# Three closing stages in one program, and the attention's own slots scaled and transposed instead of multiplied by diagonals

## The diff under test

In the attention, the two spread matrices made from the identity go. For each of the four sums, ScalarE scales slot 0 by its weight, VectorE multiplies slot 1 by its weight and adds it, and TensorE transposes the result into the bank of sums. Only the one-hot slot is still multiplied by a spread matrix, into the same bank.

The three last stages (iterations, polynomial layer, experts) become streams of one block in `finish`, with shared PSUM banks. VectorE adds, takes statistics and normalises by quads and pairs of quads as the last iterations end; the polynomial layer is written out for its 32 tiles, without the copies of zeros, prepares the next quad within the current one and stores every quad. The first quad of the last stage is gathered tile by tile with a semaphore for each tile, and summed and measured tile by tile. Weights of the iterated layer are loaded during the attention, those of the polynomial layer in `ffn_weights`, and those of the experts at the start of `finish`. The diff is cut to its core; what is left out moves the old code into the new functions.

```diff
...
+            wt, ln_w, ln_b, b_row = k.ffn_in
+            for to, of in ((wt, "ffn_wt"), (ln_w, "ln_w"), (ln_b, "ln_b"), (b_row, "ffn_b")):
+                sp.dma_start(to[:, :], d[of]).then_inc(k.ffn_loaded, 16)
...
             def put_sums(t):
                 act.wait_ge(summed, t + 1)
                 nc.scalar.activation(sums_t[:, :], bank_s[:, :], ACT.Copy).then_inc(put_s, 1)
+                if t + 1 < TILES:
+                    scale(t + 1, range(2, 4))
                 act.wait_ge(supported, t + 1)
                 nc.scalar.activation(support[:, :], bank_h[:, 0:C], ACT.Copy, scale=1.0 / HEADS).then_inc(put_u, 1)
 
+            def scale(t, heads):
+
+                act.wait_ge(weighted, t // QUAD + 1)
+                wait_from(act, summed, t - 1)
+                for h in heads:
+                    nc.scalar.activation(direct[t % 2][:, h, :], k.g[:, t, 0, 0:C], ACT.Copy,
+                                         scale=weight[(t // QUAD) % 2][:, t % QUAD, 0, h:h + 1]).then_inc(scaled, 1)
...
-            def spread_one(t, n):
-
-                if n == 0 and t >= 2:
-                    dve_.wait_ge(summed, t - 1)
-                one_hot = k.hot[:, t, :] if n == 2 else k.ident[:, :]
-                w = weight[(t // QUAD) % 2][:, t % QUAD, n, :]
-                nc.vector.tensor_tensor(spread[t % 2][:, n, :, :],
-                                        one_hot.rearrange("p (o c) -> p o c", o=1).broadcast_to([P, 1 + HEADS, C]),
+            def spread_edges(t):
+
+                wait_from(dve_, summed, t - 1)
+                w = weight[(t // QUAD) % 2][:, t % QUAD, 2, :]
+                nc.vector.tensor_tensor(spread[t % 2][:, :, :],
+                                        k.hot[:, t, :].rearrange("p (o c) -> p o c", o=1).broadcast_to([P, 1 + HEADS, C]),
                                         w.rearrange("p (h o) -> p h o", o=1).broadcast_to([P, 1 + HEADS, C]),
                                         ALU.mult).then_inc(spread_made, 1)
+
+            def add_second(t, h):
+
+                dve_.wait_ge(scaled, 4 * t + h + 1)
+                nc.vector.scalar_tensor_tensor(direct[t % 2][:, h, :], k.g[:, t, 1, 0:C],
+                                               weight[(t // QUAD) % 2][:, t % QUAD, 1, h:h + 1], direct[t % 2][:, h, :],
+                                               ALU.mult, ALU.add).then_inc(direct_made, 1)
...
             for t in range(TILES):
                 q = t // QUAD + 1
                 if t >= 1:
@@ -1304,17 +1344,18 @@
                 if q < QUADS and t % QUAD == 3:
                     weigh(q)
                 if t + 1 < TILES:
-                    for n in range(CHUNKS):
-                        spread_one(t + 1, n)
+                    spread_edges(t + 1)
                 if q < QUADS and t % QUAD == 0:
                     to_rows(q)
                 if q < QUADS and t % QUAD == 1:
                     shift(q)
                 if q < QUADS and t % QUAD == 2:
                     normalised(q)
-                if t >= 1:
-                    for number in range(5):
+                for number in range(5):
+                    if t >= 1:
                         blend(t - 1, number)
+                    if number < 4 and t + 1 < TILES:
+                        add_second(t + 1, number)
...
             def sums(t):
-                pe.wait_ge(spread_made, CHUNKS * (t + 1))
                 wait_from(pe, put_s, t)
-                for n in range(CHUNKS):
-                    mm = nc.tensor.matmul(bank_s[:, :], k.g[:, t, n, 0:C], spread[t % 2][:, n, :, :],
-                                          start=(n == 0), stop=(n == CHUNKS - 1))
-                mm.then_inc(summed, 1)
+                for h in range(1 + HEADS):
+                    if h % 2 == 0:
+                        pe.wait_ge(direct_made, 4 * t + h + 2)
+                    nc.tensor.matmul(bank_s[:, h * C:(h + 1) * C], direct[t % 2][:, h, :], k.ident[:, :],
+                                     start=(h == 0), stop=False, is_transpose=True)
+                pe.wait_ge(spread_made, t + 1)
+                nc.tensor.matmul(bank_s[:, :], k.g[:, t, 2, 0:C], spread[t % 2][:, :, :],
+                                 start=False, stop=True).then_inc(summed, 1)
...
         @block.sync
         def _(sp):
-            for to, of in ((wt, "ffn_wt"), (ln_w, "ln_w"), (ln_b, "ln_b"), (b_row, "ffn_b")):
-                sp.dma_start(to[:, :], d[of]).then_inc(w_in, 16)
+            sp.dma_start(k.poly_w1[:, 0:KPOLY], d["w1"]).then_inc(poly_in, 16)
+            sp.dma_start(w1t[:, :], d["w1t"]).then_inc(poly_in, 16)
+            sp.dma_start(bk[:, :], d["bk"]).then_inc(poly_in, 16)
+            sp.dma_start(k.poly_w2[:, :, :], d["w2"]).then_inc(k.poly_loaded, 16)
...
+    def add(dve_, g):
+
+        dve_.wait_ge(s_z, ITEMS - QUADS + g + 1)
+        xg = k.x[:, g * QUAD:(g + 1) * QUAD, :]
+        nc.vector.tensor_tensor(xg, xg, bank_z[g % 4][:, :].rearrange("p (q c) -> p q c", q=QUAD),
+                                ALU.add).then_inc(s_blend, 1)
+        dve_.wait_ge(s_blend, ITEMS + g + 1)
...
-            with dve_.Fori(0, QUADS // 2) as i:
-                for b in range(2):
-
-                    dve_.wait_ge(turned, i * 2 + (b + 1))
-                    for j in range(QUAD):
-                        t = i * (2 * QUAD) + (b * QUAD + j)
-                        ins = nc.vector.tensor_scalar(h4[b][:, j, :], k.x[:, one(t), :], k.mean[:, one(t)],
-                                                      k.rstd[:, one(t)], ALU.subtract, ALU.mult)
-                    ins.then_inc(normed, 1)
-                for jj in range(2 * QUAD):
-                    t = i * (2 * QUAD) + jj
-                    values, part = node[jj % 2], sums[jj % 2]
-
-                    nc.vector.tensor_copy(slots[:, bass.ts(t, SLOTS_SHARE)], zeros[:, :])
-
-                    dve_.wait_ge(seeded, t + 2)
...
+    def sync(sp):
+        y_rows = k.y_dram.rearrange("(p t) c -> p t c", t=TILES)
+        for q in range(QUADS):
+            sp.wait_ge(done, QUAD * (q + 1))
+            ts = slice(QUAD * q, QUAD * (q + 1))
+            sp.dma_start(y_rows[:, ts, :], k.y[:, ts, :]).then_inc(stored, 16)
...
+    def vector(dve_):
+        link = k.dve_chain.on(dve_)
+
+        def norm(q):
+            dve_.wait_ge(rsd, q // 2 + 1)
+            wait_from(dve_, turned, q - 1)
+            for j in range(QUAD):
+                t = q * QUAD + j
+                ins = nc.vector.tensor_scalar(h4[q % 2][:, j, :], k.x[:, t, :], k.mean[:, t:t + 1], k.rstd[:, t:t + 1],
+                                              ALU.subtract, ALU.mult)
+            ins.then_inc(normed, 1)
+
+        for g in range(QUADS):
+            add(dve_, g)
+            tile_stats(k, k.x, slice(g * QUAD, (g + 1) * QUAD))
+            if g % 2 == 1:
+                layer_moments(k, dve_, link, ready, slice((g - 1) * QUAD, (g + 1) * QUAD))
+            if g == 4 or g == 6:
+                norm(g // 2 - 2)
+        for t in range(TILES):
+            b, q = t % 2, t // QUAD
+            if t % QUAD == 0 and 1 <= q < QUADS - 1:
+                norm(q + 1)
+            dve_.wait_ge(seeded, t + 1)
+            for m in range(4, KPOLY):
+                n, c = m // 4, m % 4
+                if c == 0:
+                    dve_.wait_ge(wide, 4 * t + n + 1)
+                if n > 1:
+
+                    dve_.wait_ge(summed, STEPS * t + m - 7)
+                nc.vector.scalar_tensor_tensor(sums[b][:, c, :], bank_w[n][:, c * C:(c + 1) * C], node[b][:, m:m + 1],
+                                               sums[b][:, c, :], ALU.mult, ALU.add).then_inc(summed, 1)
...
+    def tensor(pe):
+        def turn(q):
+            pe.wait_ge(normed, q + 1)
+            wait_from(pe, copied, q - 1)
+            for j in range(QUAD):
+                mm = nc.tensor.transpose(bank_t[q % 2][:, j * C:(j + 1) * C], h4[q % 2][:, j, :], k.ident[:, :])
+            mm.then_inc(turned, 1)
+
+        turn(0)
+        pe.wait_ge(k.poly_loaded, 16)
+        for t in range(TILES):
+            j, q = t % QUAD, t // QUAD
+            if j == 0:
+                pe.wait_ge(copied, q + 1)
+            lhs = h4t[q % 2][:, j * C:(j + 1) * C]
+
+            wait_from(pe, put, t - 1)
+            nc.tensor.matmul(bank_n[t % 2][:, 0:KPOLY + C], lhs, k.poly_w1[:, :], start=True,
+                             stop=True).then_inc(noded, 1)
+            for n in range(4):
+
+                if t == 0:
+                    added(pe, QUADS - 4 + n)
+                elif n == 0:
+                    pe.wait_ge(seeded, t)
+                else:
+                    pe.wait_ge(summed, STEPS * (t - 1) + 4 * n)
+                nc.tensor.matmul(bank_w[n][:, :], lhs, k.poly_w2[:, 4 * n:4 * n + 4, :], start=True,
+                                 stop=True).then_inc(wide, 1)
+            if j == 2 and q + 1 < QUADS:
+                turn(q + 1)
...
+        y_made.stored_all(pool)
+        for j in range(QUAD):
```

(205 more changed lines are left out.)

965 lines of the change are left out of this document (397 added, 568 removed).

## The computation

```python
def _gat_head(h, node_adj, edge_adj, W, a):
    hW = h @ W
    ...
    att = jax.nn.softmax(att, axis=1)
    return att * edge_adj @ hW
...
def step(h, _):                      # 30 times
    h = h + 0.01 * jnp.tanh(h)
    h = h * jax.nn.sigmoid(h)
    h = _layernorm(h, ln_w, ln_b)
    h = jnp.einsum('bsc,dc->bsd', h, W) + b
...
node = h @ W1                        # 16 values to a row
hw = jnp.einsum('nc,kcf->nkf', h, W2)
x = jnp.einsum('nk,nkf->nf', node, hw)
x = adj @ x
x = x + node @ b
return jax.nn.relu(x)
...
x = x + _L0_gnn_ref(_layernorm(x), adj, adj, ...)   # two GRU cells, three attention heads
x = x + _L0_ffn_ref(_layernorm(x)[None], ...)[0]
x = x + _L1_gnn_ref(_layernorm(x), adj, ...)
x = x + _L1_ffn_ref(_layernorm(x)[None], ...)[0]    # 8 experts, top 2
```

## Baseline

| stretch, us from the span's start | what runs | PE busy | DVE busy | ACT busy | POOL busy | granted PE clock |
|---|---|---|---|---|---|---|
| 0 to 290 | reading the matrix, first gathers | 176.60 | 169.97 | 123.14 | 167.47 | 0.67 |
| 290 to 511 | attention and GRU cells | 216.05 | 161.29 | 88.14 | 126.48 | 0.99 |
| 511 to 544 | weights and statistics of the iterated layer | 1.79 | 17.88 | 0.00 | 6.55 | 0.50 |
| 544 to 1000 | 30 iterations | 445.77 | 424.71 | 443.73 | 429.91 | 0.98 |
| 1000 to 1022 | statistics of the polynomial layer, its first products | 6.66 | 10.18 | 2.69 | 5.43 | 0.53 |
| 1022 to 1162 | polynomial layer | 127.47 | 113.62 | 49.82 | 36.75 | 0.94 |
| 1162 to 1192 | store, first gathers of the last stage | 2.05 | 12.71 | 1.28 | 20.85 | 0.55 |
| 1192 to 1377 | experts | 167.49 | 155.09 | 78.77 | 90.22 | 0.97 |

### Profiler output for the unedited kernel

The page is one execution under the profiler, slowest core; times in us unless marked ns, Lnnn a source line. Parts: engine busy times, 40 slices in busy tenths (PEclk is TensorE's granted clock), DMA queues, the critical chain, the costliest instruction groups (busy, mean ns, idle before and its releaser), DMA issues. The chain is left out here.

```text
span 1377.0 us, 24227 instructions
## 1 busy us (share of the span) xinstructions
PE 1143.9 (83%) x5826; PEld 736.8 (54%) x5836; DVE 1065.5 (77%) x4667; ACT 787.6 (57%) x1519; POOL 883.7 (64%) x967
## 2 busy tenths in 40 slices
PE   5767775179999970999999999999958886399998
PEld 4323333145555530777777777777724443155555
DVE  5667566257777756899999999999857786599996
ACT  2765552023444321899999999999813332234443
POOL 3157776677777102999999999999822223756540
PEclk9676655579999995899999999999979999599999
DMA  8999992301000000000000000000000001212110
GB/s 327 377 394 359 373 369 72 70 2 14 11 11 9 12 21 4 1 1 0 0 0 0 0 0 0 0 0 0 1 32 15 15 15 39 57 41 57 40 47 16
DMA packets 37331, 96.46 MB, mean 70 GB/s; under 512 B 20706, under 2 KB 26895, under 8 KB 32786
## 3 DMA queue, kind: packets, MB, share of 16 engines
q1 hardware_dynamic: 14862, 80.45, 14.9%
q0 software_dynamic: 12288, 13.10, 4.7%
q10 hardware_dynamic: 10116, 2.16, 0.9%
HBM read 89.14 MB, written 6.54 MB: 69 GB/s over the span
## 5 line engine op out<-in xcount | busy, mean ns | idle before, releaser
L1780 PE MATMUL ffn_bank_z<-ffn_wc,ffn_turned 128*128 128x128 f32 x1920 | 279.4, 289 | 0.0
L1780 PEld LDWEIGHTS ffn_bank_z<-ffn_wc,ffn_turned 128*128 128x128 f32 x1920 | 233.6, 192 | 54.8 <-issue 54.8
L1746 POOL TENSOR_TENSOR ffn_rstd<-ffn_moments,minus_half 128x4 f32<-128x4 f32 x240 | 241.5, 1006 | 24.1 <-DVE ffn_moments L1728 19.2
L1719 DVE BATCH_NORM_STATS2 ffn_stats<-ffn_silu 128x6 f32<-128x128 f32 x960 | 199.3, 270 | 1.1 <-ACT ffn_silu L1685 1.1
L1753 POOL TENSOR_TENSOR ffn_scaled<-ffn_silu,ffn_rstd 128x384 f32<-128x384 f32 x240 | 198.6, 828 | 0.0
L1707 DVE SCALAR_TENSOR_TENSOR ffn_blend<-ffn_tanh,ffn_bank_z 128x512 f32<-128x512 f32 x232 | 159.5, 687 | 24.1 <-ACT ffn_tanh L1679 7.1
L1769 PE MATMUL ffn_bank_t<-ident,ffn_scaled 128*128 128x128 f32 x960 | 145.5, 275 | 25.7 <-POOL ffn_scaled L1753 25.7
L1685 ACT ACTIVATE ffn_silu<-ffn_blend 128x512 f32<-128x512 f32 x240 | 151.2, 630 | 0.0
L317 ACT ACTIVATE signs<-adj_rows 128x4096 bf16<-128x4096 f32 x32 | 115.3, 3616 | 62.2 <-DMA adj_rows<-in_adj 62.2
L767 POOL DMA_INDIRECT g<-t_rows,idx x96 | 92.7, 965 | 86.8 <-DVE idx L422 49.1
L1690 ACT ACTIVATE ffn_turned<-ffn_bank_t 128x512 f32<-128x512 f32 x240 | 143.2, 597 | 8.6 <-PE ffn_bank_t L1769 7.8
(11 more groups left out here) (334 smaller groups left out, 1911.7 us busy)
## 6 DMA issues: line engine op xcount, KB each, us to landing
adj_rows<-in_adj SPq DMA_DIRECT2D x32, 2048.0 KB, 14.3
x<-in_x SPq DMA_DIRECT2D x2, 1024.0 KB, 6.8
own_h<-t_rows SPq DMA_DIRECT2D x16, 128.0 KB, 2.2
y_rows<-y SPq DMA_DIRECT2D x4, 512.0 KB, 2.6
out<-x SPq DMA_DIRECT2D x8, 256.0 KB, 2.0
g<-t_rows,idx POOLq DMA_INDIRECT x96, 7.5
val<-in_adj,value_idx POOLq DMA_INDIRECT x96, 4.7
eg<-e_rows,idx POOLq DMA_INDIRECT x96, 2.5
```

Of the source, the lines that this page charges most:

```text
L1719: ins = nc.vector.bn_stats(stats[j % 2][:, q, 0:6], act_out[j % QUADS][:, q, :])
L1746: nc.gpsimd.tensor_tensor(rstd[j % 4][:, :], moments[j % 4][:, :, 1], k.minus_half[:, 0:QUAD], ALU.pow).then_inc(s_rstd, 1)
L1780: mm = nc.tensor.matmul(out, turned_sb[j % 2][:, q * C:(q + 1) * C], k.ffn_wc[:, :], start=False, stop=(q == QUAD - 1))
```

## Forecast, written ahead of the run

TensorE was taken to pace the attention, with GpSimd's gathers capping its gain. Savings of 18 + 3.5 + 11.5 + 17 + 6 = 56 us gave 1321 us, range 1304 to 1338.

## On the chip

Run time went down by 4.8%.

The kernel after took 1312.17 us in the median of four executions, against 1377.41 us in the median of four before. One of the four after, of 3831 us, is of the slow kind: it counts in this median but not in the ratio, and the other three took 1308.82, 1311.42 and 1312.92 us. The ratio of after to before is 0.9523, with a 95% interval of 0.9484 to 0.9563. That is about 66 us less (65 between the two medians); 56 us were forecast, 1321 us in a range of 1304 to 1338. The profiled execution after took 1308.82 us, its span is 1307.1 us.

The account below looks back on a forecast made before the run.

Parts of the forecast that it names:

- TensorE sets the attention's pace: Attention: TensorE is busy 216 of 221 us at full clock and sets the pace, about 6.85 us a tile.
- From 6.85 to 5.6 us a tile, and ScalarE has room: Attention: shorter TensorE products, less four short transposes, save about 1.3 us a tile; VectorE stays near 5.2 us, ScalarE has room.
- GpSimd's gathers cap the gain: Attention: GpSimd's gathers do not get faster, so the stage gains not 40 us but about 18.
- The cap lies at 459.5 us, so 18 us are gained: Attention's end: last edge value issued at 453.94; with landing, its weights can be made at about 459.5, not 476.44.
- 3.5 us at the weights, 11.5 us in the tail of the iterations: Iterated layer's weights already loaded: 3.5 us; statistics moved into the iterations' tail and 5.43 us of powers hidden: 11.5 us.
- 17 us within the layer, as its three loop borders go: Polynomial layer: three loop borders and the cold first tile go, in-line transposes return with 4 us: 17 us saved.
- 6 us before the experts: Start of the last stage: store, gathers undisturbed by the bias split, and tilewise sums give 6 us.
- Nothing in the reading stage: Stretch up to the attention's first value gather, code unchanged: a difference of 0 us was forecast.

## Looking back

### Why the prediction was right, and where its terms missed

The direction and the range held, and so did most of the mechanism: 1321 us were forecast and 1312 measured, a gain of 66 us for one of 56. The misses went both ways: the attention gave 7.8 us more than its 18, the end of the iterations 2.4 more than its 11.5, and the step before the experts 3.1 less than its 6. That they cancel in part is luck. The main cause has two independent parts. The attention's products by scaled identities were replaced by multiply-adds and transposes, which takes 25.8 us off the stage between the traces: TensorE's busy time a tile fell from 6.8 to 5.6 us. Where the stages meet, work was moved into the tails, which takes 13.9 us between the iterations and the polynomial layer, 16.7 us within that layer, 4.4 us at the iterated layer's weights and 2.9 us before the experts, with 0.8 us given back. Measured on one chip, with the kernel before at 1376.24 us, the kernel with the attention's part alone took 1352.82 us and the one with the later stages' part alone 1336.59 us.

- *TensorE sets the attention's pace.* Right. With VectorE relieved of two spreads and TensorE as before, the kernel took 1374.16 us, as good as nothing gained; with TensorE relieved of two products and VectorE as before it took 1351.35 us (one execution each).
- *From 6.85 to 5.6 us a tile, and ScalarE has room.* The work was sized rightly, the wait was missed: the quads of four tiles came every 23.62 us, 5.9 us a tile. TensorE's busy time fell as forecast, from 6.8 us a tile (136.34 of 136.90 us before) to 5.6 (111.45 us over 20 tiles), though the group of products for the sums shrank by 1.1 us a tile (2.74 to 1.66) where 1.3 were forecast. But TensorE now waits for ScalarE once a quad, 1.2 us, where the exponential needs another function table than the sigmoid. ScalarE had room in the sum of its time (77.87 busy of 118.10 us) and not at this place. With a copy in place of the exponential the quads came every 21.96 us, 5.5 us a tile, and TensorE was busy 87.80 of 87.80 us. The two table loads a quad, 1.28 us each, stand in the kernel before as well, where TensorE did not wait for them.
- *GpSimd's gathers cap the gain.* The mechanism was right, and it decides the size. In the kernel after, VectorE waits 3.81 us for the last gather's data before it makes the last weights, and makes them 201.7 us behind the first value gather. In the kernel without table loads, which had 1.66 us a quad in hand, it was 201.6 us as well, and it took 1312.36 us (one execution), nothing less. Two more kernels with the same new attention, the one with its part alone and the one with seven borders in the polynomial layer, gave 201.6 and 201.4 us.
- *The cap lies at 459.5 us, so 18 us are gained.* Of all terms this one missed most. On the clock of the trace before, 459.5 us is 207.0 us behind the first value gather; measured were 201.7, and 25.8 us gained in the stage. Two things were taken as fixed that were not. The last data landed within 2.5 us of the last issue, where 5.5 us were allowed; the page before gives 4.7 us as the median of the value gathers of the whole program, but those of the attention landed in 2.5, the median of the 24 whose landing is in that trace. And GpSimd's own issuing got shorter when VectorE's spreads of the identity went: the last gather is issued 199.2 us behind the first and no longer 201.5, and of 156 gathers 3 took more than 1.2 us, where it had been 13. It was 198.9 to 199.2 us in the three other kernels with the new attention, and 201.9 with the old attention and the new later stages. With the old products but without two of the three spreads it was 197.4 us, and with all spreads and less idle time of VectorE 203.5 us. Of the 13 long issues in the kernel before, 12 ran beside a spread, but so did 27 of the 120 that took 0.96 us or less. The Trainium skill, "SBUF — State Buffer", section "SBUF: two separate sides", states that a VectorE operation with two SBUF inputs and a GpSimd operation that reads SBUF share one pair of ports, and whichever starts first holds it for its whole instruction. The 12 of 13 would fit this, as a spread has two such inputs; that these ports are the cause was not tested. The remaining 2.5 us of the stage's gain lie behind the last weights, in four tiles at the shorter pace.
- *3.5 us at the weights, 11.5 us in the tail of the iterations.* Right in mechanism, and 4.4 and 13.9 us measured. The first polynomial step starts 0.1 us behind the start of the last statistics. TensorE's pause here is now 1.57 us and its granted clock stays at 1.00 from 961 to 971 us, where it had been 0.53 in the mean from 1000 to 1022 us before.
- *17 us within the layer, as its three loop borders go.* 16.7 measured. In the kernel before, TensorE stood still for 3.54 us at each of the three borders and its granted clock was 0.50 behind them. The written-out layer with seven borders took 169.64 us in place of 123.23, so a border costs 6.6 us, since TensorE's pause of 3.65 us is followed by products at half clock. Three such borders make 19.8 us, an estimate from the seven; that is more than the whole gain, so no part of it has to come from the loop itself or the copies of zeros, though these were not priced alone.
- *6 us before the experts.* Only 2.9 came. The forecast counted the tile-by-tile sums and forgot the order on GpSimd, where the power for the first quad (its variance to the power of minus one half) stands behind six gathers of the second:

```profile
1119.35 0.16 DVE L2169 SCALAR_TENSOR_TENSOR moe_var<-moe_both,moe_sq 128x4 f32<-128x4 f32 x1
...
1121.16 0.94 POOL L781 DMA_INDIRECT yg<-y_rows,idx  x1 [0.30 <-issue]
1122.12 1.05 POOL L2070 TENSOR_TENSOR moe_rstd<-moe_var,minus_half 128x4 f32<-128x4 f32 x1
```

  The variance is there at 1119.51 us and its power starts at 1122.12, right when the sixth gather ends. The forecast had also counted on gathers undisturbed by the splitting of the bias, but it still ran beside the first three, which took 1.79, 1.53 and 1.51 us against 0.94; before, it ran beside three others, which took 1.56, 1.64 and 1.51. That an earlier power would bring the 2.6 us was not tried.
- *Nothing in the reading stage.* It was 6.8 us shorter in the trace after. Its code is the same, and in the six other traces of that same code it took 247.33 to 250.70 us without order by the change; the difference is put down to the run, and its cause stays open.

### What to carry to other kernels

When a stage is cut below its bound, ask first which queue runs beside it at its own speed: here GpSimd's gathers, back to back at 1.25 us each, capped the attention at 201.7 us behind the first value gather, and 1.66 us a quad of further relief for TensorE brought nothing. Read that cap from the last issue and the landing of the last transfer itself, not from a median over other times, and ask whether the change itself shortens the queue. At a border between stages, price TensorE's pause together with the half clock behind it, look at where an engine with room in the sum has to do long work at one place, and look through each in-order queue for the small operation that stands behind a row of gathers.

### What the runs showed of the hardware

- Behind a pause of TensorE of 3.65 us the granted clock was down to 0.50 for the next products, 1.2 GHz in place of 2.4, which brought the whole border to 6.6 us, at all seven borders; the same came behind the three pauses of 3.54 us in the kernel before. Behind pauses of 1.57 and 0.78 us it stayed at 1.00. The Trainium skill, "TensorE: Matmul & The Clock Gate", section "Part 1: The HAM clock gate", describes these two levels and the fall after idle time; the traces agree.
- A function table load on ScalarE took 1.283 us in the mean of its 12 records from 300 to 460 us, the same before and after. The two loads a quad cost no wait of TensorE in the kernel before, and together 1.66 us a quad in the kernel after, where TensorE's work beside them is shorter. The Trainium skill, "ScalarE: Activation LUTs", section "What ACT_TABLE_LOAD costs", gives about 1283 ns, and the trace agrees; the section adds about 1380 ns for a drain at every switch, and none shows here, as ScalarE sat idle for 0.1 us in all before six loads.
- An issue of an indirect gather took 0.94 us undisturbed, with 0.30 us to the next, 1.27 to 1.45 us in the 13 long ones of the attention before, and up to 1.79 us beside VectorE's work on the bias.
